# Row minimum as bias, q normalised on GpSimd, and the preparation of the first attention moved from VectorE to ScalarE and GpSimd

## The chip, the cores and the metric

The kernel is one program on one core of a Trainium2 chip. Its engines work in order and side by side: TensorE (PE; PEld is its weight load), VectorE (DVE), ScalarE (ACT), GpSimd (POOL) and SyncE (SP), which issues the DMAs. The metric is the device time of one execution in microseconds, median of several.

## What is computed

The input is 8 sequences of 256 tokens and 128 features. A first attention (16 heads of 8 features, over every second token of each segment of 128) is added, and the sum normalised. Then come two layers, each with this for every sequence:

```
q = l2norm(q) * qs
k = l2norm(k) * ksc
q, k = rotary_xpos(q, k)
o = local_attention(q, k, v)      # bq = q * 8; windows of 64, each sees itself and the one before
x = x + o @ wo
h = shift_token(x)
h = (h - mu) / jnp.sqrt(var + 1e-05) * lg + lb
h = h @ w1 + b1
a, g = jnp.split(h, 2, axis=-1)
x = x + a * gelu(g) @ w2 + b2
```

A last sum with the input of the layers and a last normalisation give the output.

## The kernel before

A step `n` is one sequence in one layer, 16 in all (`STEPS`), and its 256 tokens are two tiles `t` of 128. Every engine has one program written out by hand, a `body(u, norm)` that works on four steps at once: `u` is projected to q, k and v; `p = u-1` has its scores and softmax; `o = u-2` its output projection, its shift by DMA and the statistics of the second normalisation; `f = u-3` its feed-forward. Engines wait for each other on named semaphores, and the order inside `body` is the order on the engine. Step bodies 11 to 15 also have `norm` set: they normalise one finished sequence and send it out.

The places that the change touches:

- Scores. `scores` (L687) first writes the mask into the two banks of `bank_s` with two matmuls of 128 rows and 512 columns (L695), then adds 32 products of a 64 by 64 corner of the array (L706, L709). `row_max` (L1217) takes the maximum per row and head, and one more instruction (L1223) makes of it the bias `nbias`, with `sc8`, the reciprocal norm of q times 8 (`scale_of_q`, L1209). `exps` (L935) applies both in the exponential. So q itself is never normalised; k is, on POOL (`normalize_k`, L492).
- The norms: squares on ACT (L932), `sum_squares` on DVE (L1197), the power -0.5 on POOL (L497).
- The feed-forward's input: `normalize_h2` on DVE (L1293), a transpose on PE (L776), then on DVE `copy_h2T` (scale and bias, L1302), `round_h2T` (L1310) and `rest_of_h2T` (L1314), then three products for each part on PE (`ffn_up`, L783).
- The first attention: PE transposes x (L566), DVE copies it (L1067) and spreads it over four groups of rows (L1070), PE takes the scores (L576), DVE the softmax's difference (`a_softmax`, L1076), ACT the exponential, PE transposes (L589) and sums (L600). `a_shares`, `a_statistics` and `a_normalize` follow on DVE, for sequences 0 to 2 and then 3 to 7; the second `a_normalize` (L1142) stands between DVE's bodies 1 and 2.
- POOL's first work: tables (L467), the low parts of the weights (L471) and, between its bodies 1 and 2, those of `w1` (L555) and of layer 1's `wqkv`.

## Time and profile before

| | before |
|---|---|
| median of 3 runs, us (lowest to highest) | 457.5 (455.97 to 459.37) |
| the profiled execution, us | 458.82 |
| its span, us | 457.0 |
| PE, DVE busy share of the span | 85%, 87% |
| ACT, POOL busy share | 70%, 56% |
| chain that ended last, by engine | PE 57%, DVE 22%, issue 10% |

The profile lists one execution: how long each engine was busy, what ended each wait, and the chain of work that ended last. Busy shares are means over stages with different limits, and a busy PE is not always PE at its peak.

### The profile page before, as it was taken

What the parts mean: (1) busy time and instruction counts of PE and PEld (TensorE: products, weight loads), DVE (VectorE), ACT (ScalarE), POOL (GpSimd) and SP (SyncE); (2) the same over time, 40 slices, a digit from 0 to 9 for tenths busy, and PEclk for the clock granted to TensorE, in tenths of its full rate; (3) what the DMA queues carried; (4) which work ended last, traced back from release to release, by engine and by line L of the source; (5) the groups of instructions that cost most, each with busy time, mean ns of one, the idle gap of its engine ahead of it and who ended that gap; (6) DMA issues with size and microseconds to landing.
All of it is one profiled execution on the core that took longest, in us unless ns stands there. A gap on an engine that the chain in (4) does not pass through costs nothing.

```text
span 457.0 us, 12909 instructions
## 1 busy us (share of the span) xinstructions
PE 390.0 (85%) x4296; PEld 318.7 (70%) x4296; DVE 396.3 (87%) x916; ACT 318.2 (70%) x883; POOL 256.2 (56%) x201
## 2 busy tenths in 40 slices
PE   3998656949999999999999999897989898969854
PEld 1776544737878787878787878776868686857744
DVE  5798469998999999999999999998999999986653
ACT  2454345827888888887888888876787878777511
POOL 2422077786575757585857575666575757562110
PEclk9997677978999999999999999998999999989887
DMA  5521010022121111111111104120202020202000
GB/s 179 181 69 36 1 57 14 25 60 73 40 64 46 40 46 42 46 40 46 40 46 40 51 36 119 36 54 24 69 29 69 29 69 29 59 30 60 19 6 23
DMA packets 25417, 23.27 MB, mean 51 GB/s; under 512 B 9477, under 2 KB 18351, under 8 KB 25391
## 3 DMA queue, kind: packets, MB, share of 16 engines
q1 hardware_dynamic: 25391, 22.93, 16.8%
q8 instruction: 15, 0.25, 0.2%
q14 instruction: 11, 0.09, 0.1%
HBM read 4.92 MB, written 1.05 MB: 13 GB/s over the span
## 4 chain that ended last, share of the span: by engine, by line
PE 57%; DVE 22%; issue 10%; DMA 4%; SPq 3%; ACT 2%; DVEq 1%; POOL 0%; POOLq 0%; ACTq 0%
PE banks L649 10%; PE banks L798 8%; PE banks L771 5%; PE banks L730 5%; PE banks L747 5%; DVE h2n L1298 4%; DMA x_parts<-x_parts 4%; PE banks L706 3%; PE banks L669 3%; PE banks L709 2%; PE banks L811 2%; PE banks L695 2%; PE banks L600 2%; DVE rot_s L1191 2%; DVE ss L1200 2%
## 5 line engine op out<-in xcount | busy, mean ns | idle before, releaser
L940 ACT ACTIVATE probs<-banks,nbias,sc 128x128 f32<-128x128 f32 x256 | 113.3, 468 | 10.0 <-DVE nbias L1223 9.9
L497 POOL TENSOR_TENSOR rnorm<-ssf,minus_half 128x16 f32<-128x16 f32 x32 | 93.6, 2924 | 30.5 <-DVE ssf L1207 30.5
L489 POOL TENSOR_TENSOR qrot<-rot_c,rot_s 128x512 f32<-128x512 f32 x32 | 40.7, 1273 | 78.0 <-DVE rot_s L1191 78.0
L932 ACT ACTIVATE squares<-banks 128x512 f32<-128x512 f32 x64 | 38.4, 600 | 32.4 <-DVE rot_s L1191 32.0
L940 ACT ACTIVATION_READ_ACCUMULATOR probs<-banks,nbias,sc 128x1 f32 x256 | 55.4, 217 | 0.0
L649 PE MATMUL banks<-wqkv_hi,hT_hi 128*128 128x512 f32 (+1 forms) x96 | 44.6, 465 | 9.3 <-ACT squares L932 7.5
L1188 DVE TENSOR_TENSOR rot_c<-banks,rot_tab 128x512 f32<-128x512 f32 x64 | 44.0, 687 | 3.4 <-PE banks L649 2.4
L1191 DVE TENSOR_TENSOR rot_s<-banks,rot_tab 128x512 f32<-128x512 f32 x64 | 43.6, 681 | 0.0
L1219 DVE TENSOR_REDUCE smax<-banks 128x8 f32<-128x1024 f32 x32 | 38.6, 1206 | 2.9 <-PE banks L709 2.9
L489 POOL TENSOR_TENSOR krot<-rot_c,rot_s 128x512 f32<-128x512 f32 x32 | 41.1, 1284 | 0.0
L747 PEld LDWEIGHTS banks<-V,probsT 128*64 128x64 f32 x512 | 32.7, 137 | 10.9 <-issue 5.9
L730 PE MATMUL banks<-ident,probs 128*128 128x128 f32 x256 | 39.0, 286 | 0.9 <-ACT probs L940 0.9
L747 PE MATMUL banks<-V,probsT 128*64 128x64 f32 x512 | 37.9, 226 | 2.1 <-ACT probsT L981 2.1
L649 PE MATMUL banks<-wqkv_lo,hT_hi 128*128 128x512 f32 (+1 forms) x96 | 39.7, 414 | 0.0
L649 PE MATMUL banks<-wqkv_hi,hT_lo 128*128 128x512 f32 (+1 forms) x96 | 39.7, 413 | 0.0
L1200 DVE TENSOR_REDUCE ss<-squares 128x16 f32<-128x1024 f32 x32 | 38.6, 1207 | 1.0 <-ACT squares L932 0.7
L971 ACT ACTIVATE wqkv_sb<-banks,b_sb 114x256 f32<-114x256 f32 (+1 forms) x48 | 22.6, 474 | 22.1 <-PE banks L798 21.7
L988 ACT ACT_TABLE_LOAD x29 | 37.2, 1283 | 0.5
L771 PE MATMUL banks<-wo_sb,oT 128*128 128x128 f32 (+1 forms) x256 | 35.9, 285 | 0.8 <-DVE X L1331 0.6
L508 POOL TENSOR_TENSOR rstd<-ve,minus_half 128x2 f32<-128x2 f32 x16 | 11.2, 701 | 44.9 <-DVE ve L1291 44.9
L771 PEld LDWEIGHTS banks<-wo_sb,oT 128*128 128x128 f32 x256 | 34.0, 201 | 3.1 <-ACT oT L956 1.6
L709 PE MATMUL banks<-kT,qT 64*64 64x128 f32 x512 | 36.0, 280 | 0.0
(119 smaller groups left out, 1117.2 us busy)
## 6 DMA issues: line engine op xcount, KB each, us to landing
V<-V_next SPq DMA_DIRECT2D x32, 256.0 KB, 2.3
Vmix<-V_next SPq DMA_DIRECT2D x16, 128.0 KB, 2.4
Vmix<-V SPq DMA_DIRECT2D x16, 128.0 KB, 2.3
wqkv_sb<-in_L_ffn_wqkv_dram SPq DMA_DIRECT2D x2, 768.0 KB, 8.9
xs<-X SPq DMA_DIRECT2D x12, 128.0 KB, 2.0
out_dram<-wqkv_sb SPq DMA_DIRECT2D x8, 128.0 KB, 1.8
x_parts<-x_parts SPq DMA_DIRECT2D x16, 56.0 KB, 2.1
X<-in_L_ffn_w_dram SPq DMA_DIRECT2D x2, 341.0 KB, 4.3
```

The costliest lines, as they stand in the source:

```text
L489: nc.gpsimd.tensor_tensor((qrot, krot)[which][t][:, :], rot_c[t][:, which, :], rot_s[t][:, which, :], ALU.add).then_inc((s_qrot, s_krot)[w ...
L497: nc.gpsimd.tensor_tensor(rnorm[t][:, :], ssf[:, :], minus_half[:, :], ALU.pow).then_inc(s_rnorm[t], 1)
L649: last = nc.tensor.matmul(bank[:, :], h[:, P * t:P * t + P], w[:, bass.ds(layer(n), 1), which, :].rearrange("p o n -> p (o n)"), start=(i ...
L709: last = nc.tensor.matmul(bank[64:P, col:col + P], qT[t][dims, h // 2, 64:P], kT[dims, h // 2, P * t:P * t + P], start=False, stop=True, s ...
L730: last = nc.tensor.transpose(bank[:, P * j:P * j + P], probs[t][:, 4 * half + j, :], ident[:, :])
L747: nc.tensor.matmul(bank_o[64:P, cols], probsT[:, SLOT[h], 64:P], (V1 if t else V0)[:, cols], start=True, stop=True)
L771: last = nc.tensor.matmul(bank_o[:, 0:DIM], oT[:, j, :], wo_sb[:, bass.ds(layer(n), 1), j, :].rearrange("p o n -> p (o n)"), start=(j == 0 ...
L940: last = nc.scalar.activation(probs[t][:, h, :], bank_s[:, half, P * (h % 4):P * (h % 4) + P], ACT.Exp, bias=nbias[t][:, h:h + 1], scale=s ...
L1188: nc.vector.tensor_tensor(heads(rot_c[t][:, which, :]), heads(bank[:, :]), table[:, :, 2 * which, :].broadcast_to([P, HEADS, DH]), ALU.mult)
L1191: nc.vector.tensor_tensor(heads(rot_s[t][:, which, :]).rearrange(half, s=2), heads(bank[:, :]).rearrange(half, s=2)[:, :, ::-1, :], table[ ...
L1200: nc.vector.tensor_reduce(ss[:, :], squares[:, :, :].rearrange("p w (h d) -> p (w h) d", d=DH), AX.X, ALU.add).then_inc(s_ss[t], 1)
L1219: nc.vector.tensor_reduce(smax[t][:, :], bank_s[:, :, :].rearrange("p a (h j) -> p (a h) j", j=P), AX.X, ALU.max).then_inc(s_smax[t], 1)
```

## The change

- The sign of q's tables is turned and the mask is +1e30, so that the scores come out negated; `row_min` writes the row minimum, which is used as the bias of the exponential as it is, with scale -1. `nbias`, `sc8` and their instructions go. q is multiplied by its reciprocal norm on POOL (`normalize`, for q as for k, in place). The squares are scaled by 8 to the power -0.5, which brings in the factor 8. The floor of the norms is taken by a second small reduction instead of a `tensor_scalar`.
- The mask is written by four matmuls with 64 rows and 64 output rows each, after one of a single column.
- ACT rounds `h2T` straight from PSUM, and DVE takes the rest from PSUM. The scale `ln_g` is multiplied into `w1` once (ACT, two instructions), and `ln_b` goes through `w1` into the biases (12 products of one column on PE, `shift_of_biases`, and 4 additions on DVE, `shift_biases`).
- The sum with EPS ahead of the reciprocal deviation moves from DVE to POOL.
- In the first attention ACT copies the transposed x and POOL spreads it, with the tables and low parts in between; DVE's shares, statistics and normalisation of sequences 0 to 2 come one sequence later.
- The bodies of PE, DVE, ACT and POOL are in another order.

The diff, cut to its core:

```diff
-                nc.vector.tensor_scalar(ssf[:, :], ss[:, :], NORM_FLOOR, None, ALU.max).then_inc(s_ssf[t], 1)
+                nc.vector.tensor_reduce(ssf[t][:, :], ss[:, :, :], AX.X, ALU.max).then_inc(s_ssf[t], 1)
...
-                nc.vector.tensor_reduce(smax[t][:, :], bank_s[:, :, :].rearrange("p a (h j) -> p (a h) j", j=P),
-                                        AX.X, ALU.max).then_inc(s_smax[t], 1)
-                dve.wait_ge(s_smax[t], n + 1)
-                dve.wait_ge(s_sc8[t], n + 1)
-                nc.vector.scalar_tensor_tensor(nbias[t][:, :], smax[t][:, :], -1.0, sc8[t][:, :],
-                                               ALU.mult, ALU.mult).then_inc(s_nbias[t], 1)
+                nc.vector.tensor_reduce(smin[t][:, :], bank_s[:, :, :].rearrange("p a (h j) -> p (a h) j", j=P),
+                                        AX.X, ALU.min).then_inc(s_smin[t], 1)
...
-                                                ACT.Exp, bias=nbias[t][:, h:h + 1], scale=sc8[t][:, h:h + 1],
+                                                ACT.Exp, bias=smin[t][:, h:h + 1], scale=-1.0,
...
+            def normalize(n, t, which):
+                rotated, done = ((s_qrot, s_qnorm), (s_krot, s_knorm))[which]
+                x = heads((qrot, krot)[which][t][:, :])
+                pool.wait_ge(s_rnorm[t], n + 1)
+                pool.wait_ge(rotated[t], n + 1)
+                nc.gpsimd.tensor_tensor(x, x, rnorm[t][:, HEADS * which:HEADS * which + HEADS].unsqueeze(2).broadcast_to(
+                    [P, HEADS, DH]), ALU.mult).then_inc(done[t], 1)
...
+                nc.tensor.matmul(bank_s[:, 0, 0:1], ident_bf[:, :], mask_bf[:, t, 0, 0:1],
+                                 start=True, stop=True, skip_group_check=True)
+                for q in range(2):
+                    for half in range(2):
+                        rows = slice(64 * half, 64 * half + 64)
+                        nc.tensor.matmul(bank_s[64 * q:64 * q + 64, half, :].rearrange("p (h j) -> p h j", h=4),
+                                         ident_bf[rows, rows],
+                                         mask_bf[rows, t, q, :].unsqueeze(1).broadcast_to([64, 4, P]),
+                                         start=True, stop=False, skip_group_check=True)
...
+            def round_h2T(n):
+                act.wait_ge(s_h2T_ps, n + 1)
+                if exists(n - 1):
+                    act.wait_ge(s_w1_ps[2], n)
+                nc.scalar.activation(h2T_hi[:, :], bank_k[:, 0:SEQ], ACT.Copy).then_inc(s_h2T_hi, 1)
...
+            def a_spread(b):
+                pool.wait_ge(s_axT, b + 1)
+                if exists(b - 2):
+                    pool.wait_ge(s_as, b - 1)
+                nc.gpsimd.tensor_tensor(
+                    a_xTg[b % 2][:, :, :, :],
+                    a_xT[b % 2][:, :].rearrange("p (s j) -> p s j", s=2).unsqueeze(2).broadcast_to([P, 2, 4, A_KEYS]),
+                    group[:, :].unsqueeze(1).unsqueeze(3).broadcast_to([P, 2, 4, A_KEYS]), ALU.mult).then_inc(s_axTg, 1)
...
+            def shift_of_biases():
+                pe.wait_ge(s_w1, 16 * DEPTH)
+                pe.wait_ge(s_ffnw, 16 * FFN_DMAS)
+                pe.wait_ge(s_ao9, BATCH)
```

What the new order does on DVE, in the second half of a body (here body 3, the first with a feed-forward input): `st` and `mv` are the statistics of the second normalisation, `h2n` its result, `ss` and `ssf` the squares' sums. Before:

```order
L1283 BN_STATS st<-x_parts 128x6 x2
...
L1256 TENSOR_TENSOR o_sb<-banks,rsums 128x512
L1213 TENSOR_SCALAR sc_0<-rnorm 128x8
L1228 COPY qT<-banks 128x512
L1298 TENSOR_SCALAR h2n<-x_parts,mv,rstd 128x128 x2
L1234 COPY kT<-banks 128x4x128
L1200 TENSOR_REDUCE ss<-squares 128x16
L1207 TENSOR_SCALAR ssf<-ss 128x16
L1307 TENSOR_SCALAR h2T<-banks,ln_gb 128x256
L1240 COPY probsT<-banks 128x512
L1312 CAST h2T_hi<-h2T 128x256
```

In the changed kernel the same place reads:

```order
L1336 BN_STATS st<-x_parts 128x6 x2
...
L1309 TENSOR_TENSOR o_sb<-banks,rsums 128x512
L1264 TENSOR_REDUCE ss<-squares 128x16
L1269 TENSOR_REDUCE ssf<-ss 128x16
L1349 TENSOR_SCALAR h2n<-x_parts,mv,rstd 128x128 x2
L1281 COPY qT<-banks 128x512
L1287 COPY kT<-banks 128x4x128
L1330 TENSOR_TENSOR hT_lo<-banks,hT_hi 64x256
L1330 TENSOR_TENSOR hT_lo<-banks,hT_hi 64x255
L1293 COPY probsT<-banks 128x512
```

The two sums now stand ahead of `h2n` and of both copies, and nothing of `h2T` is left here.

On ACT, the end of a body and the start of the next (`probs` are the exponentials of tile 1, `wqkv_sb` is the gelu's output). Before:

```order
L963 ACTIVATE V_next<-banks 128x512
L940 ACTIVATE probs,psums<-banks,nbias,sc_1 128x128 x8
L956 ACTIVATE oT<-banks 128x512
...
L988 ACT_TABLE_LOAD
L988 ACTIVATE table_use<-minus_half 128x1
...
L995 ACTIVATE hT_hi<-banks 64x256
L995 ACTIVATE hT_hi<-banks 64x255
```

Now:

```order
L1006 ACTIVATE probs,psums<-banks,smin 128x128 x4
...
L1067 ACTIVATE hT_hi<-banks 64x256
L1067 ACTIVATE hT_hi<-banks 64x255
L1022 ACTIVATE oT<-banks 128x512
L1006 ACTIVATE probs,psums<-banks,smin 128x128 x4
...
L1054 ACT_TABLE_LOAD
L1054 ACTIVATE table_use<-minus_half 128x1
...
L1060 ACTIVATE h2T_hi<-banks 128x256
```

The second four exponentials come behind the copies of `hT` and `oT`, and `h2T_hi` behind the table load.

On POOL, one body in the loop, now (before, one product `knorm` stood behind each `rnorm`, `rstd` ahead of the second `qrot`, and q had no product):

```order
L510 TENSOR_TENSOR qrot<-rot_c,rot_s 128x512
L510 TENSOR_TENSOR krot<-rot_c,rot_s 128x512
L518 TENSOR_TENSOR rnorm<-ssf,minus_half 128x16
L526 TENSOR_TENSOR qrot<-qrot,rnorm 128x512
L526 TENSOR_TENSOR krot<-krot,rnorm 128x512
...
L548 TENSOR_TENSOR mask<-x_parts,b_sb 128x256
...
L533 TENSOR_TENSOR ve<-mv,eps 128x2
L535 TENSOR_TENSOR rstd<-ve,minus_half 128x2
L518 TENSOR_TENSOR rnorm<-ssf,minus_half 128x16
```

For tile 1 the additions of q and k now follow the power instead of leading it, each with its product behind.

## Rows read from the trace of the kernel before

**Rows 1.** Stretches: PE, PEld, DVE, ACT, POOL busy (instructions); PE clock, DMA.

```profile
231.90:253.60 21.70, 20.68 (x242) 17.34 (x241) 20.64 (x46) 18.57 (x54) 14.29 (x10) 1.00 0.15 45
340.40:362.10 21.70, 19.79 (x233) 16.57 (x233) 20.98 (x52) 17.10 (x50) 14.29 (x11) 1.00 0.17 51
```

**Rows 2.** The chain that ended last, in order of time: start, us, what.

```profile
218.56 0.59 PE banks L730 x4
...
226.10 0.43 PE banks L695 x2
...
240.26 0.59 PE banks L730 x4
```

**Rows 3.** DVE in order of time, steady: start, us [idle before].

```profile
202.63 1.20 DVE L1200 TENSOR_REDUCE ss<-squares 128x16 f32<-128x1024 f32 x1
...
218.64 1.22 DVE L1219 TENSOR_REDUCE smax<-banks 128x8 f32<-128x1024 f32 x1
219.89 0.17 DVE L1223 SCALAR_TENSOR_TENSOR nbias<-smax,sc 128x8 f32<-128x8 f32 x1
...
221.03 0.69 DVE L1256 TENSOR_TENSOR o_sb<-banks,rsums 128x512 f32<-128x512 f32 x1
```

**Rows 4.** ACT in order of time, steady.

```profile
202.22 0.64 ACT L956 ACTIVATE oT<-banks 128x512 f32<-128x512 f32 x1
202.87 1.28 ACT L988 ACT_TABLE_LOAD   x1
...
204.28 0.75 ACT L995 ACTIVATE hT_hi<-banks 64x256 fp32r<-64x256 f32 x2
...
220.45 0.45 ACT L940 ACTIVATE probs<-banks,nbias,sc 128x128 f32<-128x128 f32 x1
```

**Rows 5.** Groups by line and shape: count | busy us, mean ns | idle before.

```profile
L497 POOL TENSOR_TENSOR rnorm<-ssf,minus_half 128x16 f32<-128x16 f32 x32 | 93.6, 2924 | 30.5 <-DVE ssf L1207 30.5
L502 POOL TENSOR_TENSOR knorm<-krot,rnorm 128x512 f32<-128x512 f32 x32 | 33.4, 1043 | 2.5
L1307 DVE TENSOR_SCALAR h2T<-banks,ln_gb 128x256 f32<-128x256 f32 x16 | 8.7, 544 | 0.6 <-issue 0.6
```

**Rows 6.** PE in order of time, first attention.

```profile
10.20 1.16 PE L576 MATMUL banks<-a_xTg,a_xT 32*64 32x256 f32 x16 [2.01 <-DVE a_dif L1083]
...
16.32 1.16 PE L576 MATMUL banks<-a_xTg,a_xT 32*64 32x256 f32 x16
...
21.34 1.15 PE L576 MATMUL banks<-a_xTg,a_xT 32*64 32x256 f32 x16
...
42.78 1.16 PE L576 MATMUL banks<-a_xTg,a_xT 32*64 32x256 f32 x16
```

**Rows 7.** DVE in order of time, the second normalisation between bodies 1 and 2.

```profile
91.88 0.34 DVE L1146 TENSOR_SCALAR a_xn<-a_x,a_mv,a_rstd 128x128 f32<-128x128 f32 x1
...
93.13 1.70 DVE L1146 TENSOR_SCALAR a_xn<-a_x,a_mv,a_rstd 128x128 f32<-128x128 f32 x1
...
98.80 1.21 DVE L1223 SCALAR_TENSOR_TENSOR nbias<-smax,sc 128x8 f32<-128x8 f32 x1
```

**Rows 8.** POOL in order of time, the same stretch.

```profile
89.07 2.94 POOL L497 TENSOR_TENSOR rnorm<-ssf,minus_half 128x16 f32<-128x16 f32 x1 [2.05 <-DVE ssf L1207]
92.09 1.04 POOL L502 TENSOR_TENSOR knorm<-krot,rnorm 128x512 f32<-128x512 f32 x1
93.09 1.66 POOL L555 TENSOR_TENSOR w_lo<-X,w_hi 128x682 fp32r<-128x682 f32 x1
...
96.29 3.69 POOL L471 TENSOR_TENSOR wqkv_lo<-wqkv_sb,wqkv_hi 128x512 fp32r<-128x512 f32 x3
```

**Rows 9.** PE in order of time: starts of two bodies with `norm`.

```profile
357.08 0.44 PE L635 MATMUL banks<-ident,xs 128*128 128x128 f32 x2
...
380.06 0.44 PE L635 MATMUL banks<-ident,xs 128*128 128x128 f32 x2
```

**Rows 10.** DVE in order of time, last body, with POOL idle.

```profile
442.04 0.60 DVE L1298 TENSOR_SCALAR h2n<-x_parts,mv,rstd 128x128 f32<-128x128 f32 x2 [0.82 <-POOL rstd L508]
```

More of the change, by code:

```diff
@@ L141, in build @@
         squares = sb("squares", [P, 2, INNER])
-        ss = sb("ss", [P, 2 * HEADS])
-        ssf = sb("ssf", [P, 2 * HEADS])
+        ss = sb("ss", [P, 2 * HEADS, 2])
+        ssf = [sb(f"ssf{i}", [P, 2 * HEADS]) for i in range(2)]
         rnorm = [sb(f"rnorm{i}", [P, 2 * HEADS]) for i in range(2)]
@@ L555, in _ @@
                 nc.gpsimd.tensor_tensor(lo[:, :], w1_raw[:, l, :], hi[:, :].bitcast(F32), ALU.subtract).then_inc(s_w1_lo, 1)
-            rest_of_wqkv(1)
+            for which in range(3):
+                rest_of_wqkv(1, which)
             walk(pool, body, 2)
@@ L621, in _ @@
             a_values(BATCH - 1)
+            def shift_of_biases():
+                pe.wait_ge(s_w1, 16 * DEPTH)
+                pe.wait_ge(s_ffnw, 16 * FFN_DMAS)
+                pe.wait_ge(s_ao9, BATCH)
+                for l in range(DEPTH):
+                    for half in range(2):
+                        for c, (at, size) in enumerate(CHUNKS):
+                            col = SEQ + 6 * l + 3 * half + c
+                            last = nc.tensor.matmul(bank_o[0:size, col:col + 1],
+                                                    w1_raw[:, l, half * HID + at:half * HID + at + size],
+                                                    ln_gb[:, 1, l:l + 1], start=True, stop=True)
+                last.then_inc(s_b1_ps, 1)
             def transpose_h(n):
@@ L880, in _ @@
             pe.wait_ge(s_wlo, 3)
-            pe.wait_ge(s_bf, 2)
+            pe.wait_ge(s_bf, 5)
             pe.wait_ge(s_wts, 16 * WTS_DMAS)
-            for u in range(-1, FULL):
+            body(-1, False)
+            body(0, False)
+            shift_of_biases()
+            for u in range(1, FULL):
                 body(u, False)
@@ L1131, in a_statistics @@
                 last.then_inc(s_ast, 1)
-                nc.vector.memset(a_ve[:, part, :], EPS)
                 dve.wait_ge(s_ast, n)
@@ L1138, in a_statistics @@
                 dve.wait_ge(s_amv, n)
[L1139 to L1140 removed]
+                nc.vector.tensor_scalar(a_ve[:, part, :], a_mv[:, part, :, 1], EPS, None, ALU.add).then_inc(s_ave, 1)
             def a_normalize(half):
```

314 lines of the change are left out of this document (156 added, 158 removed).

## The prediction, made blind

> **What bounds the kernel now.** I read the stretches first, then the chain that ended last, then each engine in order of time over one step, and last the places outside the steady steps.
>
> A steady step takes 21.70 us, and PE is busy for 20.68 of them, DVE for 20.64, ACT for 18.57, POOL for 14.29 [rows 1]. Two engines are full, so neither busy share says which one ends a step. The chain does: it runs over PE nearly all the way and leaves it once per step. I cut a step at the end of the scores of tile 1, which is 218.56 and again 240.26 [rows 2]. From there to the mask of the next scores (226.10) it is 7.54 us, which I call the head; from the mask to the next cut it is 14.16 us, the rest. In the rest PE runs without a gap. In the head PE has some 6.5 us of work and waits about 1 us for DVE's `h2n`. With `norm`, a step takes 380.06 - 357.08 = 22.98 us [rows 9]; there DVE is the fuller engine, 20.98 us against 19.79 in a stretch of 21.70 [rows 1].
>
> **The steady step, part by part.** What is taken off DVE per step: twice the bias instruction (0.17 us) [rows 3], twice `sc8` (about as much), `h2T`'s scaling (0.54 us) [rows 5] and its rounding (some 0.2 net of overlap), the EPS addition (some 0.15): 1.6 us. Most of this is no gain by itself. `h2T`'s part lies behind PE's rest, and is not waited for. So I go through the head, with times from the cut.
>
> DVE: `smax` starts at 0.08, the bias is ready at 1.5. `o_sb` starts at 2.47 (221.03) because it waits for PE's sums, not for DVE [rows 3]; removing the bias instruction ahead of it saves nothing here. Then, new, comes the sum of squares of tile 1 (1.25 us from start to start of its successor, from the row of 1.20) [rows 3] with the small reduction. That one has no row; it is bounded by nothing and by 0.4 us, a third of the 1.20 for 32 times as many elements, and I take 0.2. Then `h2n`. Beside POOL's products it took about 1.17 us in two; alone it takes 0.60 [rows 10]. In the new order POOL is at a power then, not at a product, so I take 0.6. Two copies of 0.6 follow. 2.47 + 0.62 + 1.45 + 0.6 + 1.2 + 0.1 for the signal = 6.45 us.
>
> ACT: the exponentials of tile 1 start at 1.89 (220.45). Eight took from 198.75 (a step earlier) to 202.22, so four take 1.74 us. Behind the first four now come `hT` (0.75), `oT` (0.65) and only then the other four [rows 4]; the next scores wait for these. 1.89 + 1.74 + 0.75 + 0.65 + 1.74 = 6.77, with the signal 6.8 us. ACT ends last, so the head is 6.8 us, 0.74 less than now. PE's own work in it is 5.8 us, since four transposes (0.44) go to the rest.
>
> POOL: the power takes 2.92 us and a product 1.04 [rows 5]. The new products of q cost 2.1 us a step: 14.3 + 2.1 + 0.3 for the EPS addition (no row of this shape; bounds 0.1, and 0.7, the power of the same two columns) = 16.7 us, still under 21. Tile 0's q is ready at about 1.25 and k at 2.3, both before PE's transposes at 3.7. `rstd` is ready at 4.05, before `h2n` at 4.55. Tile 1's q is ready at 9.9, PE asks at 12. If this cover went, each 0.1 us would cost 0.1 per step.
>
> The rest: two masks are 0.43 us of PE per scores [rows 2]. Four matmuls on four corners of the array that run side by side take half, 0.21, and the single column some 0.03: 0.2 saved twice per step. One after another they would take 0.85, that is 0.4 more, twice. The 64 by 64 products that follow (L706, L709) do start four at a time, so I take the first. Four transposes are added (0.44). `h2T_hi` is now behind ACT's table load: 6.8 + 1.28 + 0.1 + 0.4 = 8.6, and PE comes to `ffn_up` at 6.8 + 1.3 + 0.45 = 8.55: a tie, and 0.15 for `h2T_lo` behind it. 14.16 - 0.4 + 0.44 + 0.15 = 14.35.
>
> Step: 6.8 + 14.35 = 21.2 against 21.70, and eight of them (bodies 3 to 10) give **-4.0**.
>
> **Bodies with `norm`.** `norm_statistics` (1.4 us) now stands between the output projection's sum and the last rotation, so the row minimum starts 1.3 us behind the cut. ACT's last square, two copies and then the exponentials start at 2.9 instead of 1.9. Head 7.8, step 22.15 against 22.98 [rows 9]. Five of them: **-4.0**. One of the five took longer than 23 us; I count nothing for that.
>
> **The first attention.** PE's cycle without a wait is 21.34 - 16.32 = 5.02 us; from 10.20 to 42.78, six cycles, it was 5.43 on average [rows 6], because of DVE's shares, statistics and copies. Without the copies (about 1 us each) DVE has 2.5 us per cycle and the extras fit. POOL's spread has no row: between 1.04, as the product with one broadcast [rows 5], and 1.3; both are two cycles ahead of need, except at the first sequence, where it comes 0.8 us later than DVE's; DVE's softmax no longer stands behind sequence 1's copies, which gives more back. 6 x 0.41 + 0.4 = **-2.9**.
>
> **The shift of the biases** puts 12 products of one column on PE ahead of the first transposes of q. They have no row; 0.1 us each (32 sums with 64 weight columns in 1.84 us) or 0.2 at most. 1.3 us, of which DVE's earlier sum hides most: **+0.4**.
>
> **The second normalisation** is where the change costs most. Ten `a_xn` follow body 1 on DVE. Those that ran while POOL was at its power (89.07 to 92.01) took 0.34 each, six of them; the next four each sat beside one POOL product, and took 1.08 to 1.70, and the bias at 98.80 took 1.21 for the same reason [rows 7, 8]. So one such instruction gets through per POOL product. In the new order the sum comes before DVE's copies: from `ssf` DVE has 2.95 us of copies before the first `a_xn`, and the power takes 2.92. So all ten meet products: for q and k of tile 1 4.6 us, `w_lo` twice 1.66, `wqkv_lo` 3.69 [rows 8], 11.6 in all. The row minimum ends 15.9 us after `ssf`, where the bias ended 11.0 after it; `ssf` itself is 2.3 earlier. **+2.6**, with PE waiting at `o_sb` all the time.
>
> The Trainium skill (SBUF — State Buffer, "Who interferes with whom") says that the two engines take their shared pair of ports as a lock for the whole of an instruction. By the rows the power does not hold it in that way, and the products do; the sum goes by the rows.
>
> **The end.** Two bodies lose two bias instructions each from the path: **-0.8**.
>
> Sum: -4.0 - 4.0 - 2.9 + 0.4 + 2.6 - 0.8 = -8.7. The profiled execution took 458.82 us with a span of 457.0; it becomes 450.1. It is 1.3 above the median of 457.5, so the median becomes 448.8, rounded 449.
>
> **Rivals.** (a) *More of DVE's relief counts* (0.22). If ACT's chain is shorter than I sum it, PE is the only bound: 20.7 - 0.4 = 20.3 per step, eight times -1.4, five times -1.6 with `norm`, and `a_xn` starts inside the power (+0.4 only): -11.2 - 8.0 - 2.9 + 0.8 - 0.8 = -22, 435 us. For it: all engines but PE have at least 1.7 us of room. Against: the head is a chain through three engines, and room on an engine doesn't shorten it.
>
> (b) *The gain is eaten* (0.20): `h2n` still meets POOL's products (1.17, head 7.05) and the masks save nothing. Steps -0.1, with `norm` -0.3, masks and the rest as summed: -0.8 - 1.5 - 2.9 + 3.0 - 0.8 = -3.0, 454.5 us; a little more and it is the same as before.
>
> (c) *ACT becomes the bound and it is slower* (0.08). The four exponentials and `h2T_hi` stand behind copies that wait for PE's transposes of `o_sb`. Every 0.1 us by which that chain is later than I sum it costs 0.1 in 13 steps, 1.3 in all. From 1.0 us per step it is slower by over 1%; at 1.1 it would be 463 us. Against: `o_sb`'s transposes end near 3.7, and the copy comes at 4.4.
>
> (d) *`h2n` stands behind the power* (0.03). In the new order it begins with POOL's power of tile 1; if that held DVE back for its 2.92 us, the head would be 9.5 and 13 steps cost 2.7 each: -8.7 + 35, 484 us. The six `a_xn` of 0.34 inside a power speak against it [rows 7, 8]. This is what the lock of the Trainium skill (SBUF — State Buffer, "Who interferes with whom") would do; by that rule it is 484, by the rows 449.
>
> **Numbers.** My forecast (445 to 453.5 by its own bounds) has 0.47, (a) 0.22, (b) 0.20, (c) 0.08, (d) 0.03. The range 439 to 459 takes in (b), and half the way to (a). A measurement of this kernel can tell about 1% from no change. Faster by over 1% (under 452.9): 0.65. Within 1%: 0.24. Slower: 0.11.
>
> **What would show it.** Steady steps of 21.2 us with ACT's second four exponentials ending just ahead of the mask; `h2n` near 0.3 each; the four masks starting together; steps with `norm` near 22.2; PE's cycle of 5.0 in the first attention and its end near 48; `a_xn` near 1.2 each and PE's wait at `o_sb` between bodies 1 and 2 of 8 us instead of 5.8. Wrong it would be, above all, if `a_xn` falls into the power, or if another clock in the first 100 us moves the two engines against each other.

## The result, and the profile after

The changed kernel takes 438.26 us (median of 4, 436.77 to 441.54) beside 458.44 us before: 0.9587 of it, 95% interval 0.9506 to 0.9668. The forecast was 449 with a range from 439 to 459. The direction was right; the gain, some 20 us, is more than twice the 8.5 forecast, and the median lies 0.7 us under the range. The profiled executions have spans of 457.0 and 436.0 us.

The page's first part, and two stretches with the columns of [rows 1], a steady step and one with `norm`:

```profile
PE 378.4 (87%) x4416; PEld 316.9 (73%) x4416; DVE 356.6 (82%) x787; ACT 299.0 (69%) x909; POOL 299.7 (69%) x257
```

```profile
214.75:235.42 20.67, 20.09 (x250) 17.37 (x246) 18.21 (x40) 17.17 (x56) 16.53 (x14) 1.00 0.15 48
...
298.37:320.47 22.10, 20.57 (x251) 17.48 (x247) 20.00 (x48) 17.03 (x56) 17.22 (x15) 1.00 0.16 50
```

Against [rows 1], DVE has lost 2.4 us of a steady step, PE 0.6, and POOL has gained 2.2. PE now stands still for 0.58 of 20.67 us. I cut both executions at PE's transposes of x that close a body. A negative number is time gained:

| stretch (before; after) | before | forecast | after |
|---|---|---|---|
| start and first attention (to 50.75; 45.22) | 50.75 | -2.9 | 45.22 (-5.5) |
| bodies 0 to 3 (to 133.88; 131.58) | 83.13 | +2.5 | 86.36 (+3.2) |
| 7 steady steps (to 285.96; 276.75) | 152.08 | -3.5 | 145.17 (-6.9) |
| 4 steps with `norm` (to 380.06; 364.66) | 94.10 | -3.3 | 87.91 (-6.2) |
| end | 76.94 | -1.6 | 71.34 (-5.6) |

The second row adds up opposite errors. Body by body it is 15.33, 18.82, 27.42, 21.56 before and 16.32, 21.82, 27.56, 20.66 after: +1.0, +3.0, +0.1 and -0.9, where 0, +0.4, +2.6 and -0.5 were forecast.

**The steady step.** The chain that ended last, after, from one cut (the end of tile 1's scores) to the next; it answers to [rows 2]:

```profile
232.93 0.59 PE banks L780 x4
...
235.59 0.70 DVE o_sb L1309
236.30 0.04 issue
236.34 0.66 PE banks L812 x4
237.00 0.44 PE banks L713 x4
237.44 0.44 PE banks L728 x4
237.87 0.10 issue
237.97 1.15 PE banks L821 x8
239.12 0.22 PE banks L830 x2
239.34 0.44 PE banks L780 x4
239.78 0.34 PE banks L744 x4
...
240.99 0.59 PE banks L780 x4
```

The head is 239.78 - 232.93 = 6.85 us, and PE runs through it but for the turn over `o_sb`; neither `h2n` nor the exponentials end it. Of the 0.58 us in which PE stands still, 0.48 are at `o_sb` and 0.10 behind the transposes of k. The rest, 20.67 - 6.85 = 13.82 us, is where the forecast of 14.35 was too long. Mask and scores take 240.99 - 239.78 = 1.21 us, where the same place of [rows 2], from 226.10 to the transposes that start at 227.56, took 1.46.

ACT, DVE and POOL at the same place one step earlier (cut at 212.26; columns of [rows 3]):

```profile
218.03 0.38 ACT L1006 ACTIVATE probs<-banks,smin 128x128 f32<-128x128 f32 x1
```

```profile
216.78 0.19 DVE L1269 TENSOR_REDUCE ssf<-ss 128x16 f32<-128x32 f32 x1
216.88 0.59 DVE L1349 TENSOR_SCALAR h2n<-x_parts,mv,rstd 128x128 f32<-128x128 f32 x2
```

```profile
217.04 2.93 POOL L518 TENSOR_TENSOR rnorm<-ssf,minus_half 128x16 f32<-128x16 f32 x1 [0.60 <-DVE ssf L1269]
```

The last exponential ends at 6.15 us behind the cut (forecast 6.77). `h2n` lies beside the power and takes 0.59 us for two, as beside an idle POOL [rows 10]; rival (d) is out.

**Behind DVE's body 1**, and so in PE's body 2, the ten `a_xn` answer to [rows 7] (DVE, then PE):

```profile
88.51 1.38 DVE L1207 TENSOR_SCALAR a_xn<-a_y,a_mv,a_rstd 128x128 f32<-128x128 f32 x1
...
95.12 1.66 DVE L1207 TENSOR_SCALAR a_xn<-a_x,a_mv,a_rstd 128x128 f32<-128x128 f32 x1
...
99.13 0.19 DVE L1299 RECIPROCAL rsums<-psums 128x8 f32<-128x8 f32 x1
```

```profile
101.06 1.12 PE L812 MATMUL banks<-ident,o_sb 128*128 128x128 f32 x4 [6.82 <-DVE o_sb L1309]
```

**Between bodies 0 and 1** stand the twelve products of the bias shift (24 matmul records), bare on PE at a granted clock of 0.50 (the lower level, 1.2 GHz):

```profile
61.99 4.63 PE L663 MATMUL banks<-ln_gb,X 128*114 128x1 f32 x24
```

**The first attention**, PE's score products, which answer to [rows 6], and the granted clock (PE busy, clock) behind them:

```profile
9.53 1.16 PE L606 MATMUL banks<-a_xTg,a_xT 32*64 32x256 f32 x16 [2.39 <-DVE a_dif L1146]
...
14.08 0.69 PE L606 MATMUL banks<-a_xTg,a_xT 32*64 32x256 f32 x16
...
24.42 0.69 PE L606 MATMUL banks<-a_xTg,a_xT 32*64 32x256 f32 x16
...
31.78 1.16 PE L606 MATMUL banks<-a_xTg,a_xT 32*64 32x256 f32 x16 [3.81 <-DVE a_dif L1146]
```

```profile
24.40:28.00 3.60, 3.17 (x60) 1.00 0.11 11
28.00:32.00 4.00, 0.22 (x8) 0.81 0.14 8
32.00:36.00 4.00, 4.00 (x48) 0.50 0.06 15
```

A row is one sequence: eight products, each with two records. From the third sequence on they take 0.69 us, not 1.16, and a cycle 3.45 us, not 5.02. Then PE waits 3.81 us for DVE's shares, the clock falls, and the cycles are 4.8 us again.

**Where the steps with `norm` and the end gained.** In the kernel before, DVE waited there for the transfer of `x_parts` (two waits, this trace):

```profile
310.46 0.49 DVE L1283 BATCH_NORM_STATS2 st<-x_parts 128x6 f32<-128x128 f32 x2 [1.92 <-DMA x_parts<-x_parts]
...
404.04 0.49 DVE L1283 BATCH_NORM_STATS2 st<-x_parts 128x6 f32<-128x128 f32 x2 [1.70 <-DMA x_parts<-x_parts]
```

One transfer took up to 3.8 us there, where the median is 2.0. After the change the longest was 2.8, and `add_attention` stands ahead of `norm_statistics`, so that 4.0 us lie between it and `st` in a step with `norm` (3.8 in the next body) and not 3.1.

Behind the second of these waits PE stood still for 2.32 us at `o_sb` and, a microsecond of work later, for 1.05 us at `h2n`; then the granted clock fell to its lower level (1.2 GHz). Here is the stretch in the columns of [rows 1], and the eight transposes of `probs` in it and one body earlier:

```profile
408.00:410.00 2.00, 2.00 (x10) 2.00 (x11) 1.97 (x4) 0.49 (x2) 1.14 (x2) 0.50 0.00 0
...
383.94 1.04 PE L730 MATMUL banks<-ident,probs 128*128 128x128 f32 x8
...
408.32 1.91 PE L730 MATMUL banks<-ident,probs 128*128 128x128 f32 x8
```

From start to start `h2n`, `probs` and the projection took 0.48 + 1.71 + 1.43 us there and 0.28 + 0.88 + 0.89 one body earlier: 1.6 us more. The changed kernel has a clock of 1.00 at the same place.

### The profile page after: what moved, and what is told of

Same layout as the page of the kernel before. It is cut to its first block, busy times and chain, and to the rows that moved or that the text cites. A ratio compares the mean times of both kernels' runs of the same rounds, so it can differ in the third digit from the quotient of the medians.

```text
span 436.0 us, 13152 instructions
## 1 busy us (share of the span) xinstructions
PE 378.4 (87%) x4416; PEld 316.9 (73%) x4416; DVE 356.6 (82%) x787; ACT 299.0 (69%) x909; POOL 299.7 (69%) x257
## 3 DMA queue, kind: packets, MB, share of 16 engines
HBM read 4.92 MB, written 1.05 MB: 14 GB/s over the span
## 4 chain that ended last, share of the span: by engine, by line
PE 44%; DVE 12%; issue 10%; POOL 7%; DMA 2%; SPq 1%; ACT 1%; DVEq 1%; POOLq 0%; ACTq 0%
PE banks L693 9%; PE banks L848 7%; PE banks L797 5%; PE banks L821 5%; PE banks L780 4%; PE banks L812 3%; PE banks L713 3%; PE banks L861 2%; DVE ss L1264 2%; POOL rnorm L518 2%; PE banks L756 2%; DVE rot_s L1250 2%; PE banks L728 2%; DMA x_parts<-x_parts 2%; DVE o_sb L1309 1%
## 5 line engine op out<-in xcount | busy, mean ns | idle before, releaser
L1006 ACT ACTIVATE probs<-banks,smin 128x128 f32<-128x128 f32 x256 | 90.3, 374 | 9.2 <-DVE smin L1276 9.1
L1006 ACT ACTIVATION_READ_ACCUMULATOR probs<-banks,smin 128x1 f32 x256 | 55.0, 215 | 0.0
L1047 ACT ACTIVATE probsT<-banks 128x512 f32<-128x512 f32 x48 | 28.9, 602 | 28.8 <-PE banks L780 28.8
L1378 DVE SCALAR_TENSOR_TENSOR wqkv_sb<-banks,b_sb,wqkv_sb 114x256 f32<-114x256 f32 (+1 forms) x48 | 21.8, 478 | 23.4 <-ACT wqkv_sb L1037 23.4
L780 PE MATMUL banks<-ident,probs 128*128 128x128 f32 x256 | 40.2, 280 | 0.0
L1276 DVE TENSOR_REDUCE smin<-banks 128x8 f32<-128x1024 f32 x32 | 38.3, 1196 | 0.3 <-PE banks L759 0.2
L821 PEld LDWEIGHTS banks<-wo_sb,oT 128*128 128x128 f32 x256 | 32.2, 191 | 6.2 <-issue 2.4
```

What stands on the lines that cost most here:

```text
L780: last = nc.tensor.transpose(bank[:, P * j:P * j + P], probs[t][:, 4 * half + j, :], ident[:, :])
L821: last = nc.tensor.matmul(bank_o[:, 0:DIM], oT[:, j, :], wo_sb[:, bass.ds(layer(n), 1), j, :].rearrange("p o n -> p (o n)"), start=(j == 0 ...
L1006: last = nc.scalar.activation(probs[t][:, h, :], bank_s[:, half, P * (h % 4):P * (h % 4) + P], ACT.Exp, bias=smin[t][:, h:h + 1], scale=-1 ...
L1276: nc.vector.tensor_reduce(smin[t][:, :], bank_s[:, :, :].rearrange("p a (h j) -> p (a h) j", j=P), AX.X, ALU.min).then_inc(s_smin[t], 1)
```

## The experiments

Unless said otherwise an edit is made to the changed kernel, "step" is the distance of PE's transposes of x in steady bodies (20.67 us there, 21.70 before), and the time is the median of four runs or more.

**1. Full masks.**

```diff
-                nc.tensor.matmul(bank_s[:, 0, 0:1], ident_bf[:, :], mask_bf[:, t, 0, 0:1], ...)
-                for q in range(2): ...  # four of 64 rows, 64 outputs
+                for half in range(2):
+                    nc.tensor.matmul(bank_s[:, half, :]..., ident_bf[:, :], mask_bf[:, t, 0, :]..., ...)
```

> The changed kernel with one part undone: each mask is written again by two matmuls of 128 rows and 512 columns, in place of the single column and the four quarters. In the two traces a mask with its 32 score products takes 1.46 us in the kernel before (226.10 to 227.56) and 1.21 us in the changed one (239.78 to 240.99). Theory 1, TensorE alone sets the steady step: both blocks get 0.25 us longer again, the step goes from 20.67 to 21.2 us, and over 13 steps and the ends the kernel is 6 to 8 us slower than the changed one, about 445 us. Theory 2, the head's chain over ScalarE sets it, and the masks only count at half: 20.9 us per step, about 441 us. Theory 3, VectorE and ScalarE set the step: no change, 438 us.

440.17 us (ratio 0.958, 0.9515 to 0.9644), step 20.97. Mask and scores take 1.47 and 1.46 us again (223.59 to 225.06), 0.51 more per step; 0.20 comes back in the projection behind them (0.70 instead of 0.90 us). So the quarters are worth 0.30 us per step here, where TensorE sets it. The numbers are those of theory 2 (20.9 us, 441 us), but PE waits for nothing but `o_sb` in this step as before, so the cause is that of theory 1 with a smaller price. The steps with `norm` stay at 22.10 us: there the quarters are worth nothing. The medians alone (1.9 us) would not tell it; the steps do.

**2. The quarters alone, in the kernel before.**

> The kernel before with one part of the change alone: the single column and the four quarters in place of the two full masks (the mask still -1e30). Undone in the changed kernel, this part cost 0.30 us per steady step (20.97 against 20.67). Theory 1, TensorE sets the end of each step also in the kernel before: 21.7 goes to 21.4 us per step or lower, 3 to 5 us less in all, 453 to 455 us. Theory 2, in the kernel before a step is closed by VectorE (20.64 us busy, and the wait for h2n), and TensorE's saving only lengthens its wait for h2n: 21.7 us per step, 458 us. The wait for h2n (1.02 us before) tells: under theory 1 it stays near 1.0, under theory 2 it grows by 0.2 to 0.3.

460.89 us (1.0055, 1.0012 to 1.0098), step 21.81: nothing gained, as theory 2 said, but by another way. The wait for `h2n` did not grow (1.04), and two new ones came (PE in order of time):

```profile
226.75 0.66 PE L768 MATMUL banks<-ident,o_sb 128*128 128x128 f32 x4 [0.18 <-DVE o_sb L1264]
228.89 0.44 PE L786 MATMUL banks<-ident,h2n 128*128 128x128 f32 x2 [1.04 <-DVE h2n L1306]
...
233.32 0.37 PE L804 MATMUL banks<-h2T_lo,w_hi 128*114 128x256 f32 x1 [0.18 <-DVE h2T_lo L1324]
```

**3. Less on VectorE alone, in the kernel before**: h2T's scale and bias and its low part left out.

```diff
-                nc.vector.tensor_scalar(h2T[:, :], bank_k[:, 0:SEQ], ln_gb[:, 0:1], ln_gb[:, 1:2], ...)
-                nc.vector.tensor_copy(h2T_hi[:, :], h2T[:, :]).then_inc(s_h2T_hi, 1)
+                nc.vector.tensor_copy(h2T_hi[:, :], bank_k[:, 0:SEQ]).then_inc(s_h2T_hi, 1)
-                nc.vector.tensor_tensor(h2T_lo[:, :], h2T[:, :], h2T_hi[:, :].bitcast(F32), ...)
```

> The kernel before with h2T's scale and bias and its low part left out (the high part is rounded from PSUM, and the third product takes it again, so what TensorE does is the same, and the scale, the bias and the low part are missing from the computation): VectorE has 0.6 to 0.7 us less per step, and nothing else is changed. Theory 1, VectorE closes the step in the kernel before (which is why TensorE's 0.3 us of quarters gained nothing there): 21.1 us per step, 449 to 451 us. Theory 2, the step is closed by a loop through h2n and the sums, which this does not shorten, since what is left out lies behind it where VectorE is waited for by nobody: 21.6 to 21.7 us, 457 us.

456.41 us (0.9946, 0.9894 to 0.9998), step 21.53. `ffn_up` took 2.14 us instead of 2.31, the wait for `h2n` stayed at 1.02: theory 2, but for 0.17 us.

**4. Both of these at once.**

> The kernel before with both: the masks in quarters (alone: 21.81 us per step against 21.70, with new waits of 0.18 us for h2T's low part and for o_sb) and h2T without scale, bias and low part (alone: 21.53 us, TensorE's waits unchanged; the scale, the bias and the low part are missing from the computation). Theory 1, in the kernel before two chains of nearly the same length close a step, TensorE's own work with its wait for h2n, and VectorE's full row; taking from one leaves the other, and taking from both shows both gains: 21.1 to 21.2 us per step, 450 us or less. Theory 2, the quarters are worth nothing in the old order whatever VectorE does, since the wait for h2n grows by what they save: 21.5 us again, 456 us.

453.73 us (0.9863, 0.982 to 0.9906), step 21.28: the quarters now bring 0.25 us. That is theory 1: two chains of nearly the same length closed the old step, PE with its wait for `h2n`, and DVE's full row.

**5. VectorE's load put back.**

```diff
+                nc.vector.tensor_scalar(spare4[2 * t][:, :], spare3[:, 0:HEADS], ...)       # behind row_min
+                nc.vector.tensor_scalar(spare4[2 * t + 1][:, :], spare3[:, 0:HEADS], ...)
+                nc.vector.tensor_scalar(spare[:, 0:SEQ], bank_k[:, 0:SEQ], ...)             # ahead of h2T_lo
+                nc.vector.tensor_copy(spare2[:, 0:SEQ], spare3[:, 0:SEQ])
```

> The changed kernel with as much work put back on VectorE as the change took off in a steady step, on tiles that nobody reads: two instructions of 128 by 8 behind each row minimum, and ahead of h2T's rest one of 128 by 256 from PSUM and one rounding of 128 by 256, together some 1.3 us. Theory 1, TensorE bounds the changed kernel and VectorE has 2.4 us of room (18.2 of 20.67 busy): 20.67 to 20.9 us per step, 438 to 441 us. Theory 2, the relief of VectorE is still what counts, as it did before the change where the quarters alone gained nothing: the step grows by most of the 1.3 us, to 21.5 us or more, 449 us.

450.35 us (0.9826, 0.9776 to 0.9877), step 21.53. This is theory 2. DVE is busy 19.51 of 21.40 us, so it is not full, and yet two thirds of the added 1.3 us show. A part of it is a wait that can be read, 0.59 us for h2T's low part; DVE's place in the order counts, not its share.

```profile
228.01 0.37 PE L851 MATMUL banks<-h2T_lo,w_hi 128*114 128x256 f32 x1 [0.59 <-DVE h2T_lo L1365]
```

**6. TensorE's old order** (q, o, k, h2, both halves of the exponentials, projection, scores).

> The changed kernel with TensorE's old order at the start of a body: q before o, then k, h2, both halves of the exponentials of tile 1, the output projection, the scores. Everything else as changed. Theory 1, with the new order TensorE does not wait for the second four exponentials nor for h2n in the head; in the old one it reaches the second half of the exponentials at about 6.3 us behind the cut, when they just end, and starts the scores about 0.7 us later, of which 0.44 comes back in the rest: 20.9 to 21.1 us per step, 441 to 444 us in all. Theory 2, the orders are worth the same and all comes from the masks and from the work taken off VectorE: 20.7 us per step, 438 us. Theory 3, the old order with the new ScalarE order stalls on h2n as before: over 21.5 us per step, 450 us.

448.1 us (0.9783, 0.972 to 0.9845), step 21.49: more than theory 1 said, and nearly theory 3, as PE waits 0.8 us for `h2n` again. The scores wait in turn for the sum of squares, `h2n` and `qT` on DVE (chain of waits):

```profile
219.44 1.22 DVE ss L1263
220.79 0.11 DVE h2n L1348
...
221.30 0.69 DVE qT L1280
```

**7. ScalarE's old order** (all eight exponentials, then `hT` and `oT`).

> The changed kernel with ScalarE's order at the end of a body turned back in one place: all eight exponentials of tile 1, then the copies of hT and oT. The forecast had the head end with ScalarE's second four exponentials at 6.8 us behind the cut; in the trace they end at 6.24, and TensorE comes to the mask at 6.85 us by its own work. Theory 1, the copy of oT is what TensorE would wait for: it comes 1.4 us later, at 5.7 us, where TensorE asks for it at 5.0, and the step grows by 0.7 to 0.9 us, to 21.4 us, 447 us in all. Theory 2, the last exponentials bound the head, and bringing them forward by 1.3 us gives the step something: 20.3 to 20.6 us, 434 to 437 us. Theory 3, neither: 20.7 us, 438 us.

456.82 us (0.9953, 0.9906 to 0.9999), step 22.05, nearly the whole gain. PE waits 1.50 us for `oT`, the cause of theory 1 at nearly twice its price:

```profile
228.10 1.15 PE L821 MATMUL banks<-wo_sb,oT 128*128 x8 [1.50 <-ACT oT L1022]
```

**8. VectorE's old order in one place.**

```diff
-                    sum_squares(u, 1)
-                    normalize_h2(o)
                     copy_qT(u)
+                    normalize_h2(o)
                     copy_kT(u, 0)
+                    sum_squares(u, 1)
```

> The changed kernel with VectorE's second sum of squares back where it was: qT, h2n, kT and then the sum and the small reduction. GpSimd's power of tile 1 then begins about 2 us later, and h2n lies ahead of it. Theory 1, TensorE waits for nothing of this: its only waits of a steady step are 0.48 us at o_sb and 0.1 us, q and k of tile 1 are needed some 9 us later, and GpSimd is idle 4 us per step: 20.67 us per step and 438 us. Theory 2, the early sum is what the new order lives from, since h2n beside the power takes 0.30 us each and beside a product twice that, and q of tile 1 comes too late otherwise: 21.2 us per step or more, 445 us or more.

468.1 us (1.0211, 1.0131 to 1.029), step 22.65: slower than the kernel before, and my theory 1 was plainly wrong. POOL now waits 3.71 us for the sum, and its power, two additions and two products of tile 1 end so late that k of tile 1, DVE's next sum of squares and the next power slip with them. Part of the delay is that DVE now stands 1.19 us at `qT`, ahead of the sum, until PE's transposes of q are done:

```profile
232.84 2.90 POOL L518 TENSOR_TENSOR rnorm<-ssf,minus_half 128x16 f32<-128x16 f32 x1 [3.71 <-DVE ssf L1269]
```

**9. One more product on GpSimd behind each product of q.**

> The changed kernel with one more product on GpSimd behind each product of q (a scratch tile, 128 by 512, about 1.04 us, whose result nobody reads), 2.1 us more per step: 18.6 of 20.67 us busy. Theory 1, GpSimd's new work is hidden, with room left: the step stays at 20.7 us; only at the start (beside the a_xn between bodies 1 and 2) and at the ends a microsecond or two is lost, 438 to 442 us. Theory 2, its chain from the sum of squares to q and k of tile 1 is the next limit: TensorE waits for k of tile 0 or tile 1, 21.5 us per step, 449 us.

450.19 us (0.9803, 0.9738 to 0.9868), step 21.29: between the theories. Of the 2.0 us added per step 0.6 show, though POOL was idle for 4.1. The trace says which: the product behind tile 0's q stands ahead of `rstd`, and DVE now waits for that:

```profile
221.13 0.60 DVE L1355 TENSOR_SCALAR h2n<-x_parts,mv,rstd 128x128 f32<-128x128 f32 x2 [0.53 <-POOL rstd L540]
```

In the changed kernel `rstd` ends at 216.45 and `h2n` starts at 216.88. So this chain had 0.4 us of cover (the forecast had 0.5) for 1.0 us of added work. The product behind tile 1's q ends no wait that the trace shows.

**10. The ten a_xn without low parts beside them**, by one wait ahead of `w_lo`: `pool.wait_ge(s_axn, 2)`.

> The changed kernel with one wait added: GpSimd starts the low parts of w1 and of layer 1's wqkv (6.9 us) only when VectorE has written the ten a_xn between bodies 1 and 2. Theory 1, the ten a_xn are slow (0.33 to 1.66 us, 10.7 us in all) only beside GpSimd's products: four or five of them still meet the products of q and k of tile 1, the rest take 0.26 each, the ten take 6 to 7 us, and TensorE's wait for o_sb falls from 6.8 to about 2 us. GpSimd's 6.9 us then lie ahead of the next body's additions and give some of it back: 434 to 437 us. Theory 2, they are slow for another reason (transfers in the background, or the tiles that they read): the ten still take over 10 us, and the kernel is slower by the later low parts, 440 to 444 us.

436.81 us (0.9538, 0.9471 to 0.9605). The first six `a_xn`, beside q and k of tile 1, took what they took; the last four, beside nothing, 0.34 each. PE's wait fell from 6.82 to 2.25 us, and 3 of the 5.3 us gained came back in body 3. Theory 1.

**11. The ten a_xn inside the power**, ahead of the copies of body 1.

```diff
                     normalize_h2(o)
+                if isinstance(u, int) and u == 1:
+                    a_normalize(1)
                 if exists(u):
                     copy_qT(u)
```

> The changed kernel with the ten a_xn of the second normalisation moved up in VectorE's program: behind the small reduction of body 1, at which GpSimd starts its power of 2.9 us, and ahead of the copies of qT and kT, which read from the PSUM banks. Theory 1, GpSimd's products slow VectorE's instructions on SBUF alone and its power does not: the ten take 0.26 us from start to start, 2.7 us in place of 10.7, the copies are not slower beside products, o_sb is ready some 6 us earlier, and GpSimd's low parts (until 100.3) take some of it back: 432 to 435 us. Theory 2, whatever runs on GpSimd slows them: over 6 us for the ten, TensorE waits for qT and kT in addition, 438 us or more.

435.66 us (0.9513, 0.9473 to 0.9553). All ten beside the power:

```profile
85.48 0.34 DVE L1207 TENSOR_SCALAR a_xn<-a_y,a_mv,a_rstd 128x128 f32<-128x128 f32 x1
...
87.78 0.35 DVE L1207 TENSOR_SCALAR a_xn<-a_x,a_mv,a_rstd 128x128 f32<-128x128 f32 x1
```

The copies behind them, beside POOL's additions, took their usual 0.69. Theory 1. Body 2 ends 6.1 us earlier (104.80 for 110.92); a wait of 2.38 us for `x_parts` then returns a part.

**12. The bias shift in TensorE's waits** of body 0, six products ahead of the projection of tile 1 to q, six ahead of that to v.

> The changed kernel with the twelve products of the bias shift moved: six stand in body 0 ahead of the first projection of tile 1 to q, six ahead of its projection to v, where TensorE waited 2.50 and 2.24 us, in place of all twelve between bodies 0 and 1. They took 4.63 us there at half rate, the forecast put them at 1.3 us with 0.4 to pay. Theory 1, they lie bare: the stretch from the first body's to the second body's transposes of x (61.54 to 83.36, 21.8 us) falls to 18.5 us or less, and the kernel takes 434 to 435.5 us. Theory 2, what follows waits for VectorE and ScalarE anyway: under 1 us, 437.5 us.

435.85 us (0.9525, 0.948 to 0.9569). The stretch of 21.82 us is 18.06: theory 1, 3.8 us. The first attention ended 1.6 us later in this execution, which hides part of it in the median.

**13. TensorE kept busy in the first attention** by 50 transposes that nobody reads.

> The changed kernel with 50 more transposes on TensorE in the first attention, of the identity into an unused bank, result read by nobody: 30 behind the sums of sequence 4, where TensorE otherwise waits 3.8 us for VectorE's shares, and 10 behind those of sequences 5 and 6. In the changed kernel the granted clock falls to 0.50 right behind that wait (31 us) and stays there to 74 us but for one stretch. Theory 1, the wait is what lowered it: with the wait filled the clock stays at 1.00 past 45 us, the last three cycles are bound by VectorE at 4.5 us or less, the first projection starts 1 to 3 us earlier, and the kernel takes 433 to 437 us. Theory 2, the clock falls anyway in this stretch: the added transposes take up to 50 times 0.11 us of it at half rate, and the kernel is up to 4 us slower, 438 to 442 us.

437.86 us (0.9528, 0.9459 to 0.9596). The granted clock stays at 1.00 to beyond 50 us and the products at 0.69 us, so the wait is what lowered it. But the first projection starts at 45.08 (45.22). DVE, busy there without a gap, sets the last three cycles, and not the clock. Half of each theory. Two things hide a gain. The higher rate of the products came one sequence later here (19.15 us for 14.08); against kernels with that rate from 19.1 us on, which start the projection at 45.4 to 46.7 us (experiments 5, 8, 10 and 11), the start is 0.3 to 1.7 us earlier. And the traced execution had a late transfer of `x_parts` in body 3 (2.76 us of wait, 24.23 us for 20.66), so its whole time says little.

**14. Both kernels once more**, for a second trace.

> The changed kernel unchanged, for a second trace. Theory 1, the hour at which TensorE's products go from 1.16 to 0.69 us in the first attention differs from one execution to the next (it was 14 us in the first trace of this kernel, and between 17 and 29 us in kernels whose first attention is the same): the first projection's start moves between 45.2 and 49 us, the rest stays, steps of 20.67 us and 22.10 with norm. Theory 2, it belongs to the kernel: 45.2 us again within 0.3.

> The kernel before unchanged, for a second trace. Theory 1, the long wait for the transfer of x_parts where the bodies with norm begin (1.92 us, body 25.15 instead of 23.0 us; the same with the quarters alone, 26.95) belongs to this kernel: the second such body takes 25 us or more again, and the steady ones 21.70. Theory 2, it was chance: 23.0 us for all of them, and the span is 2 us shorter.

After: 437.83 us, first projection 45.38, steps 20.67 and 22.10, products at the higher rate from 14.25: theory 2. Yet kernels with the same first attention came to it between 14.0 (experiment 6) and 34.1 us (experiment 7), with starts from 45.1 to 49.1. Before: 459.48 us, start 50.44, two sequences at 0.69 us (one in the first trace), step 21.71, the second body with `norm` 25.18 us, and again two late transfers (1.97 and 2.14 us of wait): they belong to that kernel. The first of them is in experiments 2 to 4 too (2.08, 1.75 and 2.19 us).

**15. Copies and spread back on VectorE.**

> The changed kernel with the first attention's copy and spread of x back on VectorE, and GpSimd's tables and low parts in one piece again; shares, statistics and normalisation stay where the change put them. Theory 1, the relieved cycle is what let TensorE run its products at the higher rate from the third sequence (16 score products in 0.69 us instead of 1.16): here they stay at 1.16 until late, the cycle is 5.0 us or more, the projection of the first sequence starts 5 us later than at 45.2, and the kernel takes 442 to 444 us. Theory 2, only VectorE's time counts, as forecast (0.41 us per cycle, six cycles, and 0.4): 3 us later, 441 us, with the rate of the products as in the changed kernel. Theory 3, the rate rises at a point that the change doesn't touch: no more than 1 us.

440.79 us (0.9616, 0.9554 to 0.9679); the first projection starts at 48.82, 3.6 us later than at 45.22, with the higher rate from about 25 us for two sequences. That is inside the scatter of the kernels of experiment 14. Like can be compared with like, though: experiments 9 and 12 also have four sequences at 1.16, two at 0.69 and two at 1.16 us. They reach the last sequence's scores at 39.38 and 39.44 us, this kernel at 40.17. Apart from the rate the move is worth some 0.8 us up to there; what follows takes 7.4 or 8.6 us in kernels alike, by the granted clock (0.76 or 0.50).

**16. A version that beats both**: experiments 11 and 12 together, with POOL's low parts spread (w1 of layer 0 behind body 1, of layer 1 behind body 2, a third of `wqkv` behind each of bodies 3 to 5).

> The changed kernel with three moves: the bias shift in the waits of body 0, the ten a_xn inside the power of body 1, and GpSimd's low parts spread (that of layer 0's w1 behind body 1, layer 1's behind body 2, and one third of layer 1's wqkv behind each of bodies 3, 4 and 5). Theory 1, the three costs are separate and the low parts were the last thing in the way of the second: body 2 starts its additions at once, and the gains add up: 3.5 for the shift, 5 to 7 for the other two, 427 to 430 us. Theory 2, the two earlier moves only let TensorE reach a later wait (the transfers of x_parts at the first bodies, or the stream of x from a_xn): 432 to 435 us.

431.8 us (428.04 to 434.77; 0.9407, 0.9347 to 0.9468). In the profiled execution, the longest of the four (434.8 us), the first attention ended at 49.07, body 2 ended 6.0 us earlier than in the changed kernel, and a wait of 2.64 us at `o_sb` stands at the start of body 3. The gains of the early moves add up in part: both theories, one after the other.

## Why the prediction was right and wrong

The profiled span fell by 21.0 us, and 8.7 were forecast. Of the 12.3 between, 5.5 (2.2 + 1.7 + 1.6) are the two late transfers of the kernel before with the slow stretch behind the second, which the forecast put at nothing. 3.4 are the rest of the steady step. 2.6 are the first attention, where the higher rate of PE's products came early, which nothing in the change is shown to cause: that part is luck. The rest, some 0.8 us, is made up of smaller differences.

- **The steady step, head: right in size, wrong in cause.** Forecast 6.8 us by ACT's chain, measured 6.85 by PE's own work and the turn over `o_sb`. PE's work was put at 5.8 us; by the prediction's own 6.5 - 0.44 it is 6.1, and 6.85 - 0.58 = 6.3 was measured, 0.2 of it from the longer projection. With 0.58 of waiting that is longer than ACT's chain, which ended at 6.15. That ACT's order matters is right (experiment 7: 1.4 us per step), through `oT` and not through the last exponentials.
- **The steady step, rest: this is the first term that was mis-sized.** "14.16 - 0.4 + 0.44 + 0.15 = 14.35" was 13.82. The masks with their scores gave 0.50, not 0.4; the moved transposes cost 0.59, not 0.44; `ffn_up` took 2.12 us, 0.19 less than before, instead of 0.15 more, since `h2T_hi`, ready at 8.0 us behind the cut and not at 8.6, and its low part came in time; the projections took 0.20 less, of which the head pays as much. Over seven steps that is the 3.4 us between -3.5 and -6.9 (some 0.4 of it is rounding: the working gives 21.15 us, and 21.2 was taken).
- **"Two engines are full": right**, and shown by experiments 2 to 4. But "most of this is no gain by itself" was too strong: put back, DVE's 1.3 us cost 0.85 (experiment 5).
- **`h2n` beside the power (0.6) and the small reduction: right**: 0.59, and 0.10 to the next start where I took 0.2. POOL 16.53 busy for 16.7.
- **Steps with `norm`: right** at 22.10 for 22.15 (three of four; the first 21.62). "One of the five took longer than 23 us; I count nothing for that" was wrong, and it is a step of the prediction that failed: it was the late transfer, 2.2 us, which both traces of the kernel before have and neither of the changed one. That the new place of `add_attention` is what removed it was not tested by itself.
- **The end**: -0.8 forecast beside one step with `norm`, -1.6 in all, measured -5.6. 1.7 us are the second late transfer. The other 2.3 us lie in the stretch behind it (20.98 to 18.68 us between PE's waits at `o_sb`), and 1.6 of them are the lower clock behind the wait of 2.32 us; the last 0.7 stays open.
- **The first attention: -2.9 forecast, -5.5 measured.** The term counted DVE's shares at a cycle of 5.02 us and not that PE's products could run at the higher rate. They do so for four sequences; the shares then cost 3.81 us of waiting in one piece. Where only one sequence had that rate, as in the kernel before, the last scores start at 40.4 to 40.5 us (experiments 1 and 16) beside 42.78: -2.3, near the forecast. The changed kernel's 36.60 is the early rate on top.
- **The bias shift: 1.3 us and +0.4 forecast, 4.63 us and +3.0 measured** (18.82 to 21.82, with experiment 12). I priced a product by the scores' 64 weight columns at the higher rate; these load 114 columns each, with two records per product, at a granted clock of 0.50, 193 ns a record. The "32 sums" in 1.84 us were records too, of sixteen products, so that the price per product was halved. In experiment 16 twelve of the records stand in a stretch with a granted clock of 1.00 and take 105 ns each:

```profile
55.26 1.26 PE L674 MATMUL banks<-ln_gb,X 128*114 128x1 f32 x12
```

So 2.1 us of the 4.63 are the clock, and the 2.5 us left are twice the forecast's 1.3. The Trainium skill (TensorE: Matmul & The Clock Gate, "LDWEIGHTS (loading the stationary operand)") gives a load by its weight columns, which would be 95 ns for 114 columns, 24 x 95 ns = 2.3 us as an estimate; the trace agrees at the clock of 1.00, and has twice that at 0.50.
- **The second normalisation: right in cause, wrong in cost.** All ten ran behind the power and took 10.6 us (eight beside products and additions, 1.06 to 1.66 us; two fell between POOL's instructions, 0.33 and 0.34). PE's wait at `o_sb` is 6.82 us for 8, with 0.57 and 0.44 more for POOL's q and k. But body 2 took 0.1 us more, not 2.6: waits of 0.94 and 0.80 us for `probs` and the squares, which the kernel before has there, are gone. The term was mis-sized by 2.5 us, and the bias shift by 2.6 the other way. By the lock rule of the Trainium skill (SBUF — State Buffer, "Who interferes with whom") the power would hold DVE as the products do; experiment 11 shows that it does not.

Rival (a) was nearest: PE alone bounds the step (20.67 for its 20.3). That its 435 us is only 3 off is in part luck: against its sum the steady steps and the bodies 0 to 2 cost 3.4 and 3.3 us more, and the start and the steps with `norm` with the end 2.6 and 3.0 less.

## What to carry to other kernels

Where two engines are nearly full, taking work from one shows nothing, and the same edit pays once the other is relieved too: price such edits together, and test each by undoing it. An engine's idle share is no measure of its cover; VectorE and GpSimd had 2.5 and 4.1 us per step idle, and of 1.3 and 2.0 us added 0.85 and 0.6 showed. What covers an instruction is the gap between its end and the start of the one that needs it. In this kernel VectorE's work on SBUF alone belongs beside GpSimd's power, its copies from PSUM beside GpSimd's products.

## What the runs showed of the hardware that was not expected

- TensorE's eight f32 score products of one sequence (sixteen records) took 1.16 or 0.69 us at the same granted clock of 1.00 in the first 30 us, and the moment of the change differed between kernels with the same first attention (14.0 to 34.1 us), but not between two executions of the changed one (14.08 and 14.25).
- Filling one wait of 3.8 us kept the granted clock at 1.00 for some 20 us more (it fell behind 52 us and not behind 30), and brought the end of the stage forward by no more than 1.7 us, as VectorE was behind.
- Behind TensorE's waits of 2.32 and 1.05 us, close to each other in a busy stretch, the granted clock fell to 0.50, and work that took 2.05 us one body earlier took 3.6 us.
- Single transfers of `x_parts` (56 KB and less) took 3.5 to 4.1 us to land, median 2.0, where a new piece of the program begins (the loop, the loop with `norm`, the bodies behind it). In two traces of the kernel before it was the same two bodies. Records of the queues that load instructions lie in the same stretches; that they are the cause was not tested.
